# A decoder block on one core: six shared rounds and the block table become stages among the last sequences

### What does this kernel compute?

```python
x = x + attn(_layernorm(x), W_attn, b_attn, W_proj, b_proj)
x = x + xattn(ctx, ctx, _layernorm(x), Wk, Wv, bv, Wq, bq, Wo, bo)
x = x + ffn(_layernorm(x), ...)

def ffn(hidden_states, router_w, w_gate, w_up, w_down, sw_gate, sw_up, sw_down, gate_w):
    logits = x @ router_w.T
    rw, sel = jax.lax.top_k(jax.nn.softmax(logits, axis=-1), 2)
    cw = jnp.zeros((T, n_exp), x.dtype).at[jnp.arange(T)[:, None], sel].set(rw)
    h = jax.nn.silu(jnp.einsum('td,edf->etf', x, w_gate)) * jnp.einsum('td,edf->etf', x, w_up)
    moe_out = jnp.einsum('te,etd->td', cw, jnp.einsum('etf,efd->etd', h, w_down))
    shared = jax.nn.silu(x @ sw_gate) * (x @ sw_up) @ sw_down
    return moe_out + jax.nn.sigmoid(x @ gate_w.T) * shared
```

### What was edited?

Six rounds instead of three come before the blocks, all as stages of ORDER, with the table and its copy; two rounds follow the blocks. The rests of the inputs and of the expert weights move from DVE to POOL. The rounds' product moves to the buffer of q and k, their silu to the score copies, and the table's comparison gets a buffer of its own. The order of all engines' stages and the banks of the shared PSUM ring are new.

```diff
-AHEAD = 3
+AHEAD = 6
 ORDER = {
     "POOL": [
-        ("attn_out", 1, None, None),
-        ("scatter", -5, 1, None),
-        ("weights", -22, None, None),
-        ("norm_x", 10, None, 0),
-        ("scatter", -6, 0, None),
+        ("weights", -47, None, None),
+        ("split", -46, None, None),
+        ("attn_out", -16, None, None),
+        ("norm_x", -5, None, 0),
+        ("scatter", -24, 1, None),
+        ("scatter", -24, 0, None),
     ],
     "PE": [
...
+        ("scores_t", -5, None, None),
...
+        ("gate_up", -39, None, None),
...
+        ("ranks", -15, None, 0),
...
+        ("router", -11, None, None),
...
+        ("down", -40, None, None),
+        ("table", -44, None, None),
...
+        ("values", -5, None, None),
     ],
     "ACT": [
...
+        ("turn_x2", -5, None, None),
+        ("exps", -2, 0, None),
+        ("silus", -36, None, None),
+        ("turn_y", -4, None, None),
+        ("exps", -2, 1, None),
+        ("weights", -35, None, None),
+        ("project_v", 0, None, None),
+        ("split", -34, None, None),
...
     "DVE": [
-        ("weights", -36, None, None),
-        ("split", -33, None, None),
+        ("tabrow", -47, None, None),
...
+        ("route", -16, None, 0),
+        ("mix", -42, None, None),
+        ("hidden", -40, None, None),
+        ("router", -12, None, None),
+        ("ranks", -16, None, 0),
...
+        ("table", -45, None, None),
     ],
 }
-LATE = {"weights": NJ, "split": 2, "gate_up": 1}
+LATE = {"weights": NJ, "split": AHEAD + 1, "gate_up": AHEAD, "down": AHEAD, "silus": AHEAD, "hidden": AHEAD, "mix": AHEAD,
+        "table": 1, "tabrow": 1}
...
-        h_all = flat[:, 0:2 * FT * 512].rearrange("p (r f t) -> p r f t", r=2, f=FT)
-        silu = flat[:, 2 * FT * 512:3 * FT * 512].rearrange("p (f t) -> p f t", f=FT)
+        h_all = qk
+        silu = s_copy
...
-        cmp32 = vflat[:, 1536:1536 + E * 32].rearrange("p (e k) -> p e k", e=E)
+        cmp32 = sb("cmp32", [T, E, 32])[:]
...
+                for e in (2 * n, 2 * n + 1):
+                    pool.wait_ge(wgu_hi_done, e + 1)
+                    pool.tensor_tensor(wgu_lo[:, e, :], wgu_raw[e // 4][:, e % 4, :], wgu_hi[:, e, :].bitcast(fp32), ALU.subtract)\
+                        .then_inc(wgu_split, 1)
+
+            def split(g):
+                pool.wait_ge(xb_hi_done, g + 1)
+                w.ge(up_done, FT * (g - 1))
+                pool.tensor_tensor(xT_lo[:, g % 2, :], x3T[:, g * GB * T:(g + 1) * GB * T], xT_hi[:, g % 2, :].bitcast(fp32), ALU.subtract)\
+                    .then_inc(xb_split, 1)
...
             for g in range(NG):
+                if AHEAD < g + AHEAD + 1 < NG:
+                    split(g + AHEAD + 1)
...
+            def down(g):
+                bank = w.bank_free(("down", g))
+                w.ge(h_ready, FT * (g + 1))
+                if g == 0:
+                    pe.wait_ge(wd_in, 16 * NE)
+                downs_of(g, bank).then_inc(put_bank(("down", g)), 1)
+
+            def late_down(g):
+                w.ge(h_ready, FT * (g + 1))
+                w.ge(mixed, g - AHEAD - 1)
+                if g == AHEAD:
+                    pe.wait_ge(xe_y, TILES)
+                downs_of(g, PM[g % 2]).then_inc(down_done, 1)
+
+            def table(n):
+                bank = w.bank_free(("table", n))
+                pe.wait_ge(tables, 2)
...
             def split(g):
+                w.bank_read(("turn_ffn", g * GB + GB - 1))
                 w.ge(up_done, FT * (g - 1))
                 act.activation(xT_hi[:, g % 2, :], x3T[:, g * GB * T:(g + 1) * GB * T], ACT.Copy).then_inc(xb_hi_done, 1)
...
+            def late_mix(g):
+                w.ge(down_done, g - AHEAD + 1)
+                mix_from(g, PM[g % 2]).then_inc(mixed, 1)
+
+            def tabrow_stage(n):
+                bank, drain = w.bank_filled(("table", n))
+                dve.tensor_copy(tabrow[:].rearrange("p k t -> p (k t)"), bank[0:1, 0:2 * 128]).then_inc(drain, 1)
```

More of the change, by code:

```diff
@@ L82 @@
[L82 to L92, removed]
+        ("xscores", -9, None, None),
+        ("turn_ffn", -11, None, None),
@@ new lines @@
+        ("turn_x2", -8, None, None),
+        ("scores_t", -5, None, None),
+        ("turn_y", -7, None, None),
+        ("tall_sums", -6, None, None),
+        ("project_v", -3, None, None),
+        ("attn_out", -7, None, None),
+        ("gate_up", -39, None, None),
+        ("project", 0, 0, 0),
+        ("project", -1, 1, 0),
+        ("turn_x", 2, None, 0),
+        ("ranks", -15, None, 0),
+        ("turn_xprobs", -9, None, None),
+        ("router", -11, None, None),
+        ("xproject", -8, None, None),
@@ L103 @@
[L103 to L106, removed]
-        ("project_v", 0, None, None),
[L108 to L116, removed]
+        ("rstd_x", 5, None, 0),
@@ new lines @@
+        ("turn_max", -2, None, None),
+        ("rstd_xattn", -5, None, None),
+        ("xproject", -6, None, None),
+        ("copy", -1, 2, None),
+        ("copy", -1, 3, None),
+        ("rstd_ffn", -7, None, None),
+        ("route", -12, None, 0),
+        ("values", -3, None, None),
+        ("xscores", -6, None, None),
+        ("turn_ffn", -8, None, None),
+        ("turn_x2", -5, None, None),
+        ("exps", -2, 0, None),
+        ("silus", -36, None, None),
+        ("turn_y", -4, None, None),
@@ L141 @@
-LATE = {"weights": NJ, "split": 2, "gate_up": 1}
+        ("tabrow", -47, None, None),
+        ("xscores", -10, None, None),
+        ("norm_x_stats", 2, None, 0),
+        ("route", -16, None, 0),
+        ("tall_sums", -7, None, None),
+        ("mix", -42, None, None),
+        ("attn_out", -8, None, None),
+        ("norm_ffn", -11, None, None),
+        ("hidden", -40, None, None),
+        ("router", -12, None, None),
+        ("project", -1, 0, 0),
+        ("ranks", -16, None, 0),
+        ("turn_xprobs", -10, None, None),
@@ L142 @@
+        ("project", -2, 1, 0),
+        ("xout", -10, None, None),
+        ("norm_xattn", -8, None, None),
+        ("row_max", -4, 0, None),
+        ("row_max", -4, 1, None),
+        ("row_max", -4, 2, None),
+        ("row_max", -4, 3, None),
+        ("turn_x", -2, None, 0),
+        ("table", -45, None, None),
+    ],
+}
+LATE = {"weights": NJ, "split": AHEAD + 1, "gate_up": AHEAD, "down": AHEAD, "silus": AHEAD, "hidden": AHEAD, "mix": AHEAD,
+        "table": 1, "tabrow": 1}
 GROUP_STAGES = ("norm_x_stats", "rstd_x", "norm_x", "turn_x", "project", "route", "ranks")
@@ L144 @@
 FIRST_SLOT = -max(ahead for _, ahead, _, _ in ENTRIES)
-END_SLOT = B - min(ahead for name, ahead, _, _ in ENTRIES if name not in LATE)
+END_SLOT = B + 12 - min(ahead for name, ahead, _, _ in ENTRIES if name not in LATE)
 def timeline(engine):
@@ L163 @@
 W_LOADS = 15
-BANK = {"turn_xprobs": 2, "turn_x": 3, "turn_y": 2, "xproject": 0, "attn_out": 3, "values": 0, "xscores": 1, "turn_ffn": 3, "xout": 2, "turn_max": 2, "project_v": 2, "tall_sums": 1, "router": 0, "turn_x2": 0, "ranks": 3, "project": (3, 1)}
+BANK = {"turn_xprobs": 3, "turn_x": 0, "turn_y": 0, "xproject": 2, "attn_out": 1, "values": 0, "xscores": 3, "turn_ffn": 1, "xout": 3, "turn_max": 1, "project_v": 2, "tall_sums": 3, "router": 1, "turn_x2": 2, "ranks": 0, "project": (0, 0), "down": 2, "table": 3}
 def bank_fills():
@@ L494, in _ @@
             sp.wait_ge(padded, 16 * E)
-            sp.wait_ge(table_ready, 1)
+            w.bank_read(("table", 0))
             for i in range(TILES):
@@ L810, in gate_up, with downs_of @@
                         mm.then_inc(done, 1)
+            def downs_of(g, bank):
+                for f in range(FT):
+                    for t in range(GB):
+                        mm = pe.matmul(bank[:, t * C:(t + 1) * C], h_all[:, g % 2, f, t * T:(t + 1) * T],
+                                       wd[:, E, f, :], start=(f == 0 and t == 0), stop=(f == FT - 1 and t == GB - 1),
+                                       skip_group_check=True)
+                return mm
             def down(g):
-                pe.wait_ge(h_ready, FT * (g + 1))
+                bank = w.bank_free(("down", g))
+                w.ge(h_ready, FT * (g + 1))
                 if g == 0:
                     pe.wait_ge(wd_in, 16 * NE)
-                    for k in range(len(SLOT)):
-                        pe.wait_ge(drained[k], FILLS[k])
-                w.ge(mixed, g - 1)
+                downs_of(g, bank).then_inc(put_bank(("down", g)), 1)
+            def late_down(g):
+                w.ge(h_ready, FT * (g + 1))
+                w.ge(mixed, g - AHEAD - 1)
                 if g == AHEAD:
                     pe.wait_ge(xe_y, TILES)
[L821 to L826, removed]
+                downs_of(g, PM[g % 2]).then_inc(down_done, 1)
+            def table(n):
+                bank = w.bank_free(("table", n))
+                pe.wait_ge(tables, 2)
+                for k in range(2):
+                    mm = pe.matmul(bank[0:1, k * 128:(k + 1) * 128], tab[:, 2 + k, 0:1], ident[:], start=True, stop=True)
```

(59 more changed lines are left out.)

85 lines of the change are left out of this document (20 added, 65 removed).

### Where does the old version spend its time?

The page is one execution under the profiler, slowest core; times in us unless marked ns, Lnnn a source line. Parts: engine busy times, 40 slices in busy tenths (PEclk is TensorE's granted clock), DMA queues, the critical chain, the costliest instruction groups (busy, mean ns, idle before and its releaser), DMA issues. The chain is left out here.

```text
span 549.8 us, 13724 instructions
## 1 busy us (share of the span) xinstructions
PE 457.6 (83%) x4508; PEld 309.8 (56%) x4508; DVE 355.7 (65%) x1236; ACT 294.5 (54%) x951; POOL 201.7 (37%) x247
## 2 busy tenths in 40 slices
PE   4758899988988987987987977667988988888993
PEld 3324556655545555554554545456777777777783
DVE  4565667877686684685684664885566565666575
ACT  1225778786775765675775755641344444444430
POOL 8500302007117027008025033264255555555571
PEclk9959999999999997899998996768799999999998
DMA  7501000011111011001011012512122222222194
GB/s 201 150 6 41 2 22 32 19 40 38 37 37 42 26 43 36 26 31 46 28 41 36 8 37 62 163 50 64 51 83 70 79 70 78 79 74 70 50 338 119
DMA packets 41604, 34.69 MB, mean 63 GB/s; under 512 B 6464, under 2 KB 36432, under 8 KB 41536
## 3 DMA queue, kind: packets, MB, share of 16 engines
q1 hardware_dynamic: 36478, 24.51, 15.5%
q0 software_dynamic: 4320, 8.99, 4.9%
q10 hardware_dynamic: 738, 0.33, 0.2%
HBM read 17.26 MB, written 12.09 MB: 53 GB/s over the span
## 5 line engine op out<-in xcount | busy, mean ns | idle before, releaser
L591 POOL DMA_INDIRECT xs<-xrow,posu x64 | 64.3, 1005 | 148.2 <-DVE rsum L1279 134.5
L610 POOL DMA_INDIRECT ys<-ctx_t,xload x71 | 68.7, 967 | 72.3 <-ACT ctx_t L1044 54.7
L949 ACT ACTIVATE probs<-ps_scores 128x512 f32<-128x512 f32 x128 | 73.2, 609 | 13.1 <-PE ps_scores L711 11.0
L855 PE MATMUL ps_scores<-wide,xe 128*128 x213 | 68.5, 431 | 0.0
L1362 DVE COPY probs<-ps_shared 128x256 f32<-128x256 f32 x71 | 30.1, 424 | 37.8 <-PE ps_shared L863 29.2
L1157 DVE TENSOR_REDUCE negmax<-ps_scores 128x4 f32<-128x512 f32 x64 | 42.8, 676 | 17.3 <-PE ps_scores L684 13.9
L1034 ACT ACTIVATE xe<-ps_scores 128x128 fp32r<-128x128 f32 x71 | 19.7, 277 | 50.2 <-PE ps_scores L847 31.1
L872 PE MATMUL ps_shared<-wd,probs 128*128 x284 | 44.0, 277 | 0.1
L1157 DVE TENSOR_REDUCE negmax<-s_copy 128x4 f32<-128x512 f32 x64 | 42.9, 676 | 0.1
L677 PE MATMUL ps_scores<-wide,qk 32*128 32x512 f32 x256 | 37.4, 655 | 5.9 <-ACT probs L949 4.2
L1039 ACT ACTIVATE vst<-ps_scores 128x256 f32<-128x256 f32 x71 | 27.4, 386 | 26.2 <-PE ps_scores L855 25.3
(11 more groups left out here) (219 smaller groups left out, 1080.0 us busy)
## 6 DMA issues: line engine op xcount, KB each, us to landing
xload<-xs SPq DMA_DIRECT2D x71, 66.0 KB
wide<-qk SPq DMA_DIRECT2D x64, 64.0 KB, 1.9
wide<-ys SPq DMA_DIRECT2D x8, 512.0 KB, 6.8
ctx_t<-in_ctx SPq DMA_DIRECT2D x32, 64.0 KB, 2.8
out_x<-res SPq DMA_DIRECT2D x8, 256.0 KB, 3.1
ys<-ctx_t,xload POOLq DMA_INDIRECT x71
wd<-in_L_ffn_w_down SPq DMA_DIRECT2D x8, 128.0 KB, 3.5
xs<-xrow,posu POOLq DMA_INDIRECT x64
```

What stands on the lines that cost most here:

```text
L591: pool.indirect_dma_start(out=xs, out_offset=bass.IndirectOffsetOnAxis(ap=posu[:, g % 2, k, u:u + 1], axis=0), in_=xrow[:, g % 2, k, u, :] ...
L610: pool.indirect_dma_start(out=ys, out_offset=bass.IndirectOffsetOnAxis(ap=xload_i[:, i % XL, C + 1:C + 2], axis=0), in_=ybuf[:, i % 4, :], ...
L855: mm = pe.matmul(PS[i % 2][:], a[:, i % 4, :], m[:, bass.ds(e, 1), :].rearrange("p a f -> p (a f)"), start=(r == 0), stop=(r == 2))
L949: act.activation(probs[:, b % 2, j * HJ:(j + 1) * HJ, :].rearrange("p a t -> p (a t)"), SC[score_bank(("scores_t", b), j)][:], ACT.Exp)\
```

### How fast was the old version?

| what | before |
|---|---|
| median of three runs | 556.29 us |
| profiled execution, its time | 551.52 us |
| its span in the profile | 549.8 us |
| busy PE, DVE, ACT, POOL | 457.6, 355.7, 294.5, 201.7 us |
| last router product of the sequences starts | 360.67 us |
| first expert block enters PE | 387.26 us |
| first round after the blocks starts | 516.95 us |

### What happened to the run time?

Run time went down by 1.6%.

The changed kernel took 545.16 us (median of ten executions, 540.74 to 549.71), the kernel before 553.33 us beside it on the same chip. The ratio is 0.9835, with a 95% interval of 0.9791 to 0.9879: 1.65% faster. Put beside the kernel before again on two other chips, the same pair gave 0.997 [0.993, 1.0011] and 0.9915 [0.9882, 0.9949]. The gain is resolved on two chips of three, and it is small. The first profile of the changed kernel fell on a slow execution of 549.48 us, so the one shown here is of another, which took 543.33 us on the second chip, where the kernel before had a median of 546.74 us. The profile before is of an execution of 551.52 us on the first chip; differences between the two mix the change with the chips.

What follows compares the result with a forecast made beforehand. The prediction took PE to bound the kernel at its end. It reckoned 7.5 us won there less 3 us for a later first block, about 4.5 us, somewhat more if PE's clock stays up: 551 us, range 540 to 562.

Steps and rivals of the forecast that it cites:

- The sequences' slots in the main stretch would shift by a per cent or two either way, and were counted as nothing.: Slots before the last sequences, PE 86% busy (244.75 of 284 us): new order shifts them a per cent or two, counted as nothing.
- Of the rounds put among the last sequences, 8 of 19 us would lengthen the slots.: Beside the last sequences: about four staged rounds run where PE has idle time; of their 19 us, 8 lengthen those slots.
- Behind the router about 20 us would remain up to the first block, instead of 26.6.: Last router product to first block: two rounds' rest, the table and POOL's eight scatters remain, about 20 us instead of 26.6.
- The first block would be 3 us later.: Start of the expert blocks: taken as 3 us later, with POOL's rests and ACT's earlier weight rounding also named.
- Three rounds fewer at the end would give 14 us at PE and 7 to 8 us at the end.: Behind the blocks: three rounds of 4.8 us leave PE's end; POOL's additions limit the win to 7 to 8 us.
- POOL's rests and ScalarE's waiting could hold back the sequences by 15 us, up to 564 us.: Strongest way to a slower kernel: last sequences and scatters held back 15 us, giving 564 us; slower by over 1%: 0.20.
- faster by over 1%: Whole kernel: over 1% faster than the kernel before, chance 0.44, against 0.36 for within 1% and 0.20 for slower.

### Why was the prediction right in its direction and wrong in its terms?

The main cause of the measured outcome is the new order of the sequences' stages, with its banks. Put alone into the kernel before, it took 531.98 us against 546.74, a ratio of 0.9729 [0.9681, 0.9777]. PE did 3251 products from 16 to 300 us instead of 3076, and the last weighted sums came about 21 us sooner in the traces. The whole change, at 543.7 us on that chip, keeps only 3.0 of these 14.8 us; on the chip where it gained most, 8.2 us (553.33 to 545.16), that is still well below 14.8. The rest of the change, the rounds and the table as stages and POOL's subtractions, gives back about 12 us.

Point by point:

- *The sequences' slots in the main stretch would shift by a per cent or two either way, and were counted as nothing.* This step failed most. PE's idle time there fell from 39.3 to 27.0 of 284 us, and the sequences ended 19.0 us sooner. The trace had shown 14% idle PE, and 15.8 us of waits at one stage (turn_y, the transpose of the normed attention output) in 200 us; the new order was what would touch them, and the prediction put no size on it. With the order alone that stage's wait is 2.2 us.
- *Of the rounds put among the last sequences, 8 of 19 us would lengthen the slots.* Mis-sized: from the last weighted sums to the last ranks the stretch grew by 17.7 us (25.8 to 43.5; 48.6 us in two other traces of the changed kernel). Of this, 6.2 us came with the order alone (32.0 us) and 11.5 us with the rest of the change. The stretch now holds 23.1 us of rounds' products (16.97 wide, 6.09 down) where it held 5.07 us with the order alone and 4.31 us before. They filled no idle time: PE was idle in it for 8.1 us before, 9.4 us with the order alone, 9.8 us with the whole change. Each round's products stood in PE's list as a block ahead of the sequence's next stage. What made 18.0 us of products cost only 11.5 us is that the sequences' own products took 10.65 instead of 17.56 us, at a granted clock of 0.92 instead of 0.57. Where the clock was 0.75, the stretch took the 48.6 us, and PE's idle time was again 9.8 to 9.9 us.
- *Behind the router about 20 us would remain up to the first block, instead of 26.6.* This failed: it was 27.0 us (359.24 to 386.23). From the last ranks to the first block it took 21.9 us before, 22.1 us in the changed kernel, 19.2 us with the order alone and 21.7 us with three rounds staged, whether rounds were left in that stretch or not. SyncE's eight padding stores alone take 10.8 to 13.4 us of it, and with PE idle for 20.6 us there it got no shorter. The kernel before had worked off its rounds beneath this chain at little cost: behind the stores SyncE waited 2.7 us for the table's row, and by that trace taking the rounds away could save little more. In the changed kernel it does not wait for the row, but the stores start 5.9 us after the last ranks instead of 2.9, as a round's additions and products (1.12 and 1.19 us) stand before the ranks' addresses in DVE's list.
- *The first block would be 3 us later.* In the trace shown it came 1.1 us sooner (387.3 to 386.2), in the two others 2.2 and 3.5 us later. Where this is near, it is luck, the sum of two large misses of opposite sign: 19.0 us won that were not counted, and about 15 us of cost beyond the 3 allowed for (19.0 less 1.1, less 3).
- *Three rounds fewer at the end would give 14 us at PE and 7 to 8 us at the end.* The mechanism was right: PE finished 19.4 us before the end, and what follows the expert results set it. The size was 5.0 us (4.3 us against the order alone) instead of 7 to 8. The prediction reckoned one short DVE addition and one store, 4 to 5 us, behind POOL; it is 7.3 us (534.3 to 541.6). DVE's last six additions take 9.30 us in the trace, up to 1743 ns each, where before the median of the eight was 688 ns, and the end follows 6.1 us behind the last of them (535.5 to 541.6) instead of 4.0 (545.8 to 549.8).
- *POOL's rests and ScalarE's waiting could hold back the sequences by 15 us, up to 564 us.* Not at that size: the weighted sums of the sequences did not end later than before but 19.0 us sooner. With the rests back on DVE the kernel took 547.99 us against 543.82 beside it, so POOL's subtractions are 4.2 us better than those. They are not free: in a kernel with three staged rounds, all four slots later, PE waited 2.94 us for one of them ahead of the last ranks.

The predicted 551 us lay 5.8 us above the measured 545.16, inside the range of 540 to 562, and faster by over 1% was forecast as likeliest. On the two other chips the gain was 0.3 and 0.85%. The sum was near by luck: the uncounted gain and the undercounted cost nearly cancelled.

Other causes of the 12 us were tried. With a copy in place of the six staged rounds' silu, which leaves one table load of 1283 ns of nine, the kernel took 543.55 instead of 543.7 us (by the ratios, 0.9938 against 0.997, some 1.7 us less). The Trainium skill, page "ScalarE: Activation LUTs", section "What ACT_TABLE_LOAD costs", gives about 1283 ns for a load and 2.66 us in total for a switch of sets. The trace agrees on the load. Eight switches at the total would be 21 us of ScalarE by that page, an estimate. Without these eight loads the kernel was at most about 2 us faster.

What stays open. That the staged rounds stand ahead of the last ranks in PE's list is shown by the rows, and that the stretch behind the ranks does not shrink without them is shown by the kernel with three staged rounds. By two traces their place is not the whole of the 12 us. With three staged rounds moved four slots later, only one stood ahead of the ranks, as with the order alone, and PE had nearly the same work there (23.30 against 22.63 us); still the stretch to the ranks took 38.4 instead of 32.0 us, and the kernel 547.41 us, on another chip. The wait for POOL and slower DVE operations are seen in that trace; how the 12 us divide between the rounds' place, POOL's work and the rest was not shown. Which part of the new order brings its gain is open too: a change of turn_y's bank alone made the kernel before 5.9% slower (579.08 us), and the lists of single engines were not tried.

### What carries over to other kernels?

Read, stage by stage, what the stretch you take work out of is set by: if it is a chain of table, stores and loads, the work that stood under it was nearly free, and moving it elsewhere saves nothing there. Work put into slots that show idle time need not fill it: where the idle time is waits between dependent stages and the work goes in as one block, the idle time can stay, as here with 9.4 and 9.8 us; compare it before and after in that stretch, not busy shares. When a diff moves work and also reorders everything, run the new order alone first: here it took 531.98 us where the whole change took 543.7.

### What did the runs show of the hardware?

DVE's additions slowed down beside POOL's. In the changed kernel's source view the eight final additions (128x512 f32) take:

```profile
L1384 DVE TENSOR_TENSOR res<-res,x3T x8: 679/1743/1743, 523.3 to 534.8; 128x512 f32<-128x512 f32 x8
```

and in the kernel before:

```profile
L1375 DVE TENSOR_TENSOR res<-res,x3T x8: 684/688/787, 527.1 to 545.1; 128x512 f32<-128x512 f32 x8
```

The long ones stand beside POOL's five additions from 526.25 to 534.34 us; before, the last five ran after POOL had ended. It does not hold for every overlap: two additions of the kernel before that fell beside POOL's took 0.77 and 0.79 us. A small operation can suffer far more. In the kernel with three staged rounds, their stages four slots later, DVE's time line has the same operation twice, the second time during POOL's subtraction (next fence):

```profile
333.76 0.16 DVE L1257 TENSOR_SCALAR mx<-glog 128x4 f32<-128x4 f32 x1
...
349.33 2.40 DVE L1257 TENSOR_SCALAR mx<-glog 128x4 f32<-128x4 f32 x1
```

```profile
347.98 2.50 POOL L613 TENSOR_TENSOR wide<-probs,wide 128x512 fp32r<-128x512 f32 x2
350.42 1.27 POOL L619 TENSOR_TENSOR xT_lo<-x3T,xT_hi 128x512 fp32r<-128x512 f32 x1
```

The Trainium skill, page "SBUF — State Buffer", section "Who interferes with whom", says that VectorE and GpSimd share a pair of ports: a VectorE operation with two inputs in SBUF contends with GpSimd's reads, and a tensor_scalar in a two-port mode can be blocked for a whole instruction. The traces agree in part, with 1743 instead of 688 ns and 2.40 instead of 0.16 us, but for the two additions at 0.77 and 0.79 us.

ScalarE loaded tables nine times in this stretch of the changed kernel, eight of them in these groups, from 318 to 388 us (count | busy us, mean ns | idle before):

```profile
L1037 ACT ACT_TABLE_LOAD x4 | 5.1, 1283 | 0.1
...
L1016 ACT ACT_TABLE_LOAD x2 | 2.6, 1283 | 0.0
L1018 ACT ACT_TABLE_LOAD x2 | 2.6, 1283 | 0.0
```

After two of the rounds' silus (L1037) the logarithm (L1016) and the exponential (L1018) of the next normalization each loaded a table of their own, though from 16 to 318 us they alternate without a load between them.

TensorE's clock fell behind the last weighted sums in the kernel with the order alone. From 310 to 320 us it was 1.00, with PE busy for 8.39 us. The next stretches of 10 us (busy us and instructions of PE, PEld, DVE, ACT and POOL, then PE's granted clock, the transfers' share, GB/s):

```profile
320.00:330.00 10.00, 7.67 (x31) 5.76 (x32) 6.19 (x28) 5.20 (x21) 3.48 (x5) 0.63 0.75 222
330.00:340.00 10.00, 6.34 (x27) 4.67 (x26) 7.98 (x43) 5.90 (x21) 3.72 (x5) 0.50 0.28 85
340.00:350.00 10.00, 7.20 (x19) 5.44 (x20) 8.26 (x39) 5.91 (x14) 5.87 (x6) 0.51 0.12 41
```

A granted clock of 0.50 is the lower of the two levels, 1.2 GHz. The first round's twelve wide products, which stand at the end of this stretch, took 5.07 us there; with the clock up, a round's take 3.07 us. In the changed kernel, with the staged rounds in it, the clock from the last weighted sums to the last ranks was 0.92 in the trace shown and 0.75 in the two others (0.57 in the kernel with the order alone, 0.72 before). PE's busy time there was 33.71 us at 0.92, and 38.72 and 38.81 us at 0.75.
